# One-matmul feature projection of rotated keys and queries, an output projection split by halves over four banks, and a longer joint finish in the last round of the down product

### What is the reference?

```python
def rotate_half(x):
    x1, x2 = x[..., :64], x[..., 64:]
    return concatenate((-x2, x1), -1)

xn = layernorm(x)                                   # x: (4, 2048, 2048)
q, k, v = xn @ Wq.T + bq, xn @ Wk.T + bk, xn @ Wv.T + bv   # 16, 8, 8 heads of 128
q = q * cos + rotate_half(q) * sin                  # the same for k
def features(q):                                    # rand_matrix R: (64, 128)
    p = (q / norm(q)) @ R.T
    return concatenate([sin(p), cos(p)]) / sqrt(128)
# linear mixing of the heads of one token, with features(q), features(k), v
s = mixed @ Wo.T + bo
up = silu(xn @ W1.T) * (xn @ W3.T)                  # 8192 wide
g = silu(fwht(up) @ W2.T)
out = x + s * g
```

### What does the change do?

The turning takes one matmul. VectorE makes q sin in two operations of 64 partitions each, which write to the other half of the partitions, and then adds q cos and the swapped q sin; a new semaphore s_qm orders these three before the sum. The matrix RTS and its load are gone. In the output projection the loads and weight sums of column block 0 are taken in another order (first halves of k first), and the product S2T2 runs its k steps 0 to 3 on all four banks before steps 4 to 7. In the last round of the down product (P4) the bank-by-bank part begins at k step 24 and not 28.

```diff
-WO_SLOTS = (0, 1, 2, 3, 4, 5, 6, 7, 0, 1, 4, 5, 6, 7, 2, 3)
-WO_TILES = ((0, 0), (0, 1), (0, 2), (0, 3), (2, 0), (2, 1), (2, 2), (2, 3),
+WO_SLOTS = (0, 1, 2, 3, 4, 6, 5, 7, 0, 1, 4, 5, 6, 7, 2, 3)
+WO_TILES = ((0, 0), (0, 1), (0, 2), (0, 3), (2, 0), (2, 2), (2, 1), (2, 3),
...
@@ tensor_program @@
         def rotate(u):
             t.wait_ge(s_qs, u + 1)
...
-            t.matmul(P[6 + u % 2][:, :], RT[:, :], QC[u % 2][:, :], start=True, stop=False)
-            t.matmul(P[6 + u % 2][:, :], RTS[:, :], QS[u % 2][:, :], start=False, stop=True).then_inc(s_u, 1)
+            t.matmul(P[6 + u % 2][:, :], RT[:, :], QC[u % 2][:, :], start=True, stop=True).then_inc(s_u, 1)
...
-                t.wait_ge(s_ws, 4)
-                t.wait_ge(s_wt, wo_sum(cb, 2, 1))
+                if cb == 0:
+                    t.wait_ge(s_ws, 2)
+                    t.wait_ge(s_wt, wo_sum(0, 2, 0))
+                else:
+                    t.wait_ge(s_wt, wo_sum(1, 2, 1))
...
             for k in ks:
+                if cb == 0 and p == S2T2 and tt == 0 and k == 4:
+                    t.wait_ge(s_ws, 4)
+                    t.wait_ge(s_wt, wo_sum(0, 2, 1))
...
-                if cb == 1 or p not in (A, B):
+                if cb == 0 and p == S2T2:
+                    for ks in (range(4), range(4, 8)):
+                        for tt in range(4):
+                            wo_product(0, p, tt, ks)
+                elif cb == 1 or p not in (A, B):
...
         for r in range(7):
-            for kp in range(8 if r == P5 else 0, 28):
+            joint = 28 if r < P4 else 24
+            for kp in range(8 if r == P5 else 0, joint):
...
-            for kp in range(28, 32):
+            for kp in range(joint, 32):
                 ready(r, kp)
             for b in range(8):
-                for kp in range(28, 32):
+                for kp in range(joint, 32):
                     ins = down(r, kp, b)
...
@@ vector_program @@
         def rope_cos(u):
...
-            v.tensor_tensor(QC[u % 2][:, :], QB[u % 3][:, :], COS[:, c * 512:c * 512 + 512], op=ALU.mult)
+            v.tensor_tensor(QC[u % 2][:, :], QB[u % 3][:, :], COS[:, c * 512:c * 512 + 512], op=ALU.mult
+                            ).then_inc(s_qm, 1)
         def rope_sin(u):
             b, x, n, c = unit(u)
-            v.tensor_tensor(QS[u % 2][:, :], QB[u % 3][:, :], SIN[:, c * 512:c * 512 + 512],
-                            op=ALU.mult).then_inc(s_qs, 1)
+            for lo in (0, 64):
+                v.tensor_tensor(QS[u % 2][64 - lo:128 - lo, :], QB[u % 3][lo:lo + 64, :],
+                                SIN[lo:lo + 64, c * 512:c * 512 + 512], op=ALU.mult).then_inc(s_qm, 1)
+
+        def rope_sum(u):
+            v.wait_ge(s_qm, 3 * u + 3)
+            v.tensor_tensor(QC[u % 2][:, :], QC[u % 2][:, :], QS[u % 2][:, :], op=ALU.add).then_inc(s_qs, 1)
...
             for y in ys[:1]:
                 remain(y)
+            if 0 <= u < NUNIT:
+                rope_sum(u)
...
         row_sum(1, 0)
         row_sum(2, 0)
-        for i in range(2):
-            wo_weight_sum(0, 1, i)
+        wo_weight_sum(0, 1, 0)
+        wo_weight_sum(0, 2, 0)
         row_sum(1, 1)
         row_sum(2, 1)
-        for i in range(2):
-            wo_weight_sum(0, 2, i)
+        wo_weight_sum(0, 1, 1)
+        wo_weight_sum(0, 2, 1)
```

More of the change, by code:

```diff
@@ L180, in build_program @@
     RTD = din("RT2", [128, 128])
-    RTSD = din("RTSW", [128, 128])
     BANDD = din("BAND", [128, 256])
@@ L236, in build_program @@
     s_nm, s_rn, s_hi = sem("s_nm"), sem("s_rn"), sem("s_hi")
-    s_qs, s_u, s_ue = sem("s_qs"), sem("s_u"), sem("s_ue")
+    s_qm, s_qs, s_u, s_ue = sem("s_qm"), sem("s_qs"), sem("s_u"), sem("s_ue")
     s_p, s_t, s_r, s_sin = sem("s_p"), sem("s_t"), sem("s_r"), sem("s_sin")
@@ L304, in build_program @@
     RT = sb("RTs", [128, 128], BF16, actx)
-    RTS = sb("RTSs", [128, 128], BF16, actx)
     BAND = sb("BANDs", [128, 256], BF16, actx)
@@ L429, in build_program, with wo_raw @@
                     WO_OUT.append((cb, p, tt))
-    WO_RAW = {(0, A11B11): N_WO, (0, A12B21): N_WO + 2, (0, S3T3): N_WO + 4, (0, S4B22): N_WO + 6,
+    WO_RAW = {(0, A11B11): N_WO, (0, A12B21): N_WO + 2,
               (1, A11B11): N_WO + 8, (1, S3T3): N_WO + 10, (1, S4B22): N_WO + 12, (1, A12B21): N_WO + 14}
     WO_KEPT = {1: X1, 2: X2, 3: X3}
+    def wo_raw(cb, p, i):
+        if cb == 0 and p in (S3T3, S4B22):
+            return N_WO + 4 + (p == S4B22) + 2 * i
+        return WO_RAW[cb, p] + i
     def wo_bank(cb, p, tt):
@@ L450, in wo_sum @@
     def wo_sum(cb, k, i):
+        if cb == 0 and k < 3:
+            return 2 * i + k
         return 8 * cb + 2 * {1: 0, 2: 1, 3: 2, 4: 3}[k] + i + 1
@@ L679, in rotation_constants @@
             for dst, src in [(COS[:, 0:512], COSD[:, 0:512]), (SIN[:, 0:512], SIND[:, 0:512]),
-                             (BAND[:, :], BANDD.ap()), (RT[:, :], RTD.ap()), (RTS[:, :], RTSD.ap())]:
+                             (BAND[:, :], BANDD.ap()), (RT[:, :], RTD.ap())]:
                 g.dma_start(dst, src).then_inc(d_rot, 16)
@@ L885, in norm2 @@
             if u == 0:
-                t.wait_ge(d_rot, 80)
+                t.wait_ge(d_rot, 64)
             t.wait_ge(s_sq, u + 1)
@@ L996, in wo_product @@
                 if tt == 0 and k % 4 == 0 and p in (A11B11, A12B21, S4B22):
-                    t.wait_ge(*w_landed(WO_RAW[cb, p] + k // 4))
+                    t.wait_ge(*w_landed(wo_raw(cb, p, k // 4)))
                 ins = t.matmul(P[wo_bank(cb, p, tt)][:, :], wo_rows(p, k, tt), wo_weights(cb, p, k),
@@ L1180, in tensor_program @@
                     ins.then_inc(s_dq, 1)
-            for kp in range(28, 32):
+            for kp in range(joint, 32):
                 ready(r, kp)
             for b in range(8):
-                for kp in range(28, 32):
+                for kp in range(joint, 32):
                     ins = down(r, kp, b)
-                    if b == 7 and kp == 29:
+                    if b == 7 and kp % 2 == 1 and kp < 31:
                         ins.then_inc(s_dq, 1)
@@ L1448, in vector_program @@
         normalise(3)
-        v.wait_ge(d_rot, 80)
+        v.wait_ge(d_rot, 64)
         v.wait_ge(d_cst32, 32)
@@ L1555, in wo_weight_sum @@
             if k == 1:
-                v.wait_ge(*w_landed(WO_RAW[cb, A11B11] + i))
-                v.wait_ge(*w_landed(WO_RAW[cb, S3T3] + i))
+                v.wait_ge(*w_landed(wo_raw(cb, A11B11, i)))
+                v.wait_ge(*w_landed(wo_raw(cb, S3T3, i)))
                 if cb == 1:
@@ L1561, in wo_weight_sum @@
             elif k == 2:
-                v.wait_ge(*w_landed(WO_RAW[cb, S4B22] + i))
+                v.wait_ge(*w_landed(wo_raw(cb, S4B22, i)))
                 v.wait_ge(s_wt, wo_sum(cb, 1, i))
@@ L1570, in wo_weight_sum @@
             else:
-                v.wait_ge(*w_landed(WO_RAW[cb, A12B21] + i))
+                v.wait_ge(*w_landed(wo_raw(cb, A12B21, i)))
                 v.wait_ge(s_wp, WO_MADE[cb, A12B21, 3])
@@ L1889, in _host_common @@
     phase[64:, 1] = QUARTER
-    rts = np.concatenate([rt[64:], rt[:64]], axis=0)
     return {
@@ L1904, in _host_common @@
         "RT2": np.ascontiguousarray(np.concatenate([rt, rt], axis=1)),
-        "RTSW": np.ascontiguousarray(np.concatenate([rts, rts], axis=1)),
         "BAND": band,
```

### Where does the old version spend its time?

The page is one execution under the profiler, slowest core; times in us unless marked ns, Lnnn a source line. Parts: engine busy times, 40 slices in busy tenths (PEclk is TensorE's granted clock), DMA queues, the critical chain, the costliest instruction groups (busy, mean ns, idle before and its releaser), DMA issues.

```text
span 1621.7 us, 24446 instructions; the slowest of 8 cores (1608.9 to 1621.7 us)
## 1 busy us (share of the span) xinstructions
PE 1571.9 (97%) x7374; PEld 727.9 (45%) x7520; DVE 1030.7 (64%) x1684; ACT 480.1 (30%) x787; POOL 214.1 (13%) x391
## 2 busy tenths in 40 slices
PE   4999999989999999999999999999999999999998
PEld 2444444544444444444444444444444444444443
DVE  4577886877565765876658778786757970251222
ACT  2667673410133333333333333333331110100111
POOL 3211111301111111101101011001011112211110
PEclk9999999999999999999999999999999999999999
DMA  9888868499999999999999988987969999979994
GB/s 219 184 148 157 198 144 163 88 173 177 192 164 179 171 165 170 175 178 155 177 171 166 184 179 157 164 164 140 171 123 280 206 168 155 150 199 271 253 307 146
DMA packets 115646, 289.07 MB, mean 178 GB/s; under 512 B 18064, under 2 KB 32400, under 8 KB 109376
## 3 DMA queue, kind: packets, MB, share of 16 engines
q0 software_dynamic: 55472, 192.99, 68.7%
q1 hardware_dynamic: 55440, 93.46, 21.1%
q10 hardware_dynamic: 4608, 1.05, 0.3%
HBM read 386.22 MB, written 51.74 MB: 270 GB/s over the span
## 4 chain that ended last, share of the span: by engine, by line
PE 88%; DMA 6%; DVE 3%; issue 2%; ACT 1%; POOL 0%; DVEq 0%; SPq 0%; ACTq 0%; POOLq 0%
PE p L1098 47%; PE p L1120 23%; PE p L860 6%; PE p L998 5%; DMA BC<-RD 2%; PE p L1061 2%; PE p L876 1%; DMA RD<-NM 1%; DMA W<-WO 1%; DMA W<-WKQ 1%; DVE BN L1373 1%; DMA XT<-XATT 1%; DVE NM L1429 1%; PE p L897 1%; PE pt L843 0%
## 5 line engine op out<-in xcount | busy, mean ns | idle before, releaser
L1098 PE MATMUL p<-XNTF,W 128*128 128x512 bf16 x2007 | 464.7, 379 | 2.2
L1120 PE MATMUL p<-W,DT 128*128 128x512 bf16 x1756 | 385.4, 379 | 1.9
L1098 PEld LDWEIGHTS p<-XNTF,W 128*128 128x128 bf16 x2048 | 200.4, 98 | 241.6
L1120 PEld LDWEIGHTS p<-W,DT 128*128 128x128 bf16 x1792 | 175.3, 98 | 211.4 <-issue 0.2
L1098 PE MATMUL p<-XS,W 128*128 128x512 bf16 x1003 | 234.9, 379 | 1.1
L860 PE MATMUL p<-XNTA,W 128*128 128x512 bf16 x768 | 176.9, 384 | 2.0 <-ACT XNTA L1200 1.4
L723 POOL DMA_DIRECT2D W<-W x128 | 67.5, 528 | 659.2 <-PE p L1098 582.9
L1098 PEld LDWEIGHTS p<-XS,W 128*128 128x128 bf16 x1024 | 100.2, 98 | 120.8
L1690 DVE TENSOR_TENSOR SNX<-SNX,p 128x512 f32<-128x512 f32 x64 | 44.0, 688 | 130.1 <-PE p L1098 127.6
L1716 DVE TENSOR_TENSOR DT<-DT 128x1024 bf16<-128x1024 bf16 x160 | 110.5, 691 | 16.6 <-ACT DT L1286 6.5
L860 PEld LDWEIGHTS p<-XNTA,W 128*128 128x128 bf16 x768 | 75.1, 99 | 91.8 <-issue 7.5
(11 more groups left out here) (138 smaller groups left out, 1640.5 us busy)
## 6 DMA issues: line engine op xcount, KB each, us to landing
W<-W POOLq DMA_DIRECT2D x128, 512.0 KB, 9.9
W<-TD POOLq DMA_DIRECT2D x64, 512.0 KB, 9.2
PB<-W2U POOLq DMA_DIRECT2D x28, 1024.0 KB, 16.2
TD<-PB SPq DMA_DIRECT2D x28, 1024.0 KB, 19.7
W<-W2U POOLq DMA_DIRECT2D x48, 512.0 KB, 8.2
W<-WKQ POOLq DMA_DIRECT2D x24, 512.0 KB, 9.6
BC<-RD SPq DMA_DIRECT2D x48, 256.0 KB, 6.9
W<-WO POOLq DMA_DIRECT2D x16, 512.0 KB, 8.8
```

Of the source, the lines that this page charges most:

```text
L1098: ins = t.matmul(P[b][:, :], w, x_part(p, k), start=(k == 0 and p in (A11B11, S1T1)), stop=(k == 7), skip_group_check=True)
L1120: return t.matmul(P[DB[b]][:, :], stationary(r, kp, b // 2), w, start=(kp == 0 and r in (P5, P1, P2)), stop=(kp == 31), skip_group_check=True)
```

### How long did it take before?

| what | value |
|---|---|
| time, median of 3 runs | 1625.31 us (1624.86 to 1627.27) |
| the profiled execution's own time | 1623.27 us |
| its span, slowest core (core 0) | 1621.7 us |
| spans of the eight cores | 1608.9 to 1621.7 us |
| mean granted TensorE clock | 0.997 to 0.999 |
| TensorE busy | 1571.9 us, 97% |
| VectorE busy | 1030.7 us, 64% |
| ScalarE busy | 480.1 us, 30% |
| TensorE waiting on VectorE's normalised tiles (L1385), 20 to 240 us | 4.7 us in 3 waits |
| VectorE 128x512 bf16 product and the next operation behind it, start to start | 0.34 us |
| TensorE matmul of 128x512, start to start | 0.22 us |

### What happened to the run time?

Run time went up by 0.64%.

The kernel became slower: 1636.26 us (median of 4 runs, 1635.54 to 1637.17) against 1626.29 us, a ratio of 1.0064 with a 95% interval of 1.0046 to 1.0082. That is 10 us, inside the stated range of 1618 to 1639 us and on its slow side. In some executions the cores of one die show a lower granted clock and the kernel takes up to 20% longer; every median here is taken over the other executions, of the kernel before also, which was run again beside each group of experiments.

A forecast was written before the change was run, and what follows sets the result against it. In the projection units TensorE looked like the bound, but added work would make the rotation wait for VectorE. The terms 5 - 0.5 - 2.4 gave about +2 us, with a few for stalls 1628.5 us; range 1618 to 1639 us.

The forecast's parts named there:

- VectorE's 125.35 us and the added work no longer fit the stretch: 48 projection units: 149.8 us of VectorE work plus kept idle time make about 159 us, against 153 before.
- a third of VectorE's old idle time: Projection units: this share stays unusable, since VectorE stands 17.9 us in front of the broadcast norms.
- The early gain: First twelve projection units, where there are no phases yet: 2.6 us won.
- 0.34 us each, 0.68 us a unit: Projection units: two more bf16 VectorE operations a unit, 24.5 us over the 36 units of the stretch.
- +5 us: 48 projection units, net: 6 to 9 us lost where tile statistics run, 2.6 us won before.
- takes away 10.3 us: 48 projection units: one matmul of 0.22 us less a unit on TensorE, 10.3 us in all.
- the best case of 1613 us: Whole kernel: norm waits shrink by all that is added, 10 us won there, 3 elsewhere; faster had chance 0.28.
- about 0.5 us won: Output projection: the 4.14 us wait ahead of S2T2 mostly goes, but TensorE waits at the next product.
- stalls at a lower clock: Whole kernel: these may add a few us on top of about +2 us.
- about 2.4 us: End of kernel: the queue of tiles behind the last ScalarE operation shrinks by this much, banks coming 1.73 us apart.

### Why the prediction came out inside its range, and which terms were mis-sized

**What made the kernel slower.** The change takes one matmul of 0.22 us a unit off TensorE and puts 1.01 us a unit on VectorE. In the stretch where phases and tile statistics are made, VectorE, with its waits for the norms, stood so close behind TensorE that it became the pace. The last of the 48 units is turned 12.2 us later (mean of the cores). With the rotation alone put back, the kernel took 1623.35 us and turned the last unit at 249.6 us instead of 261.4 us. With the old rotation kept and 1.02 us a unit of VectorE work added that nobody waits for, it was turned at 264.2 us. VectorE's time is the cause, shown by its dose: with both matmuls kept, 0.66, 1.02 and 1.34 us a unit gave 8.1, 15.0 and 23.5 us.

**The step "VectorE's 125.35 us and the added work no longer fit the stretch" held.** The busy time of the stretch on the slowest core was 142.47 us for VectorE and 132.94 us for TensorE. The prediction kept a third of VectorE's old idle time, about 9 us, as not usable; 10.5 us were left idle on the slowest core, 4.1 to 8.4 us on the others. The early gain held too: 2.6 us were forecast for the first twelve units, and from the first turn to the 12th 2.5 us were won.

**The term "0.34 us each, 0.68 us a unit" was mis-sized, and it is the step that failed.** It measured 1.01 us. The prediction took the pair of half-height products to cost one more bf16 operation at the normal distance of 0.34 us. In the trace the two products and the operation behind them stand 0.45 us apart, and the first starts 0.12 us late. The stage was forecast at +5 us, from 2.6 us won and 6 to 9 us lost, and measured +12.2 us: from the 12th turn to the last the changed kernel lost 15.7 us. The forecast fits a unit of the size that it assumed: with the half-height pair alone, 0.66 us a unit more, and both matmuls, the last turn came 8.1 us later, and one matmul less was worth 1 to 4 us. The Trainium skill, page "VectorE: DVE Perf Modes", section "Two Vector instructions with no wait between them", states that an instruction whose input starts in another group of 32 partitions than what was last read from the same memory, or whose output in another than what was last written to it, starts only when all earlier VectorE instructions have finished. By that rule the two halves and the operation behind them are held; the trace agrees, with 0.45 against 0.34 us for bf16 products.

**The term "takes away 10.3 us" for the matmul was too large, and so was the best case of 1613 us.** The prediction counted all of the matmul's time, less what VectorE would take back. With the matmul left out and nothing added, the last turn came only 2.8 us earlier and the mean core's span fell by 4.0 us. The gain stood by the 16th turn, 3.7 us (0.8 us of it from the first turn on), and did not grow in the 32 units behind it, where VectorE has the phases to make as well. So TensorE keeping its pace and winning 10 us was not open in this kernel.

**The output projection: "about 0.5 us won" measured +2.4 us in the changed kernel and +0.8 us with the rotation put back.** The mechanism was right: the product S2T2 started 2.9 us earlier after the last values, and the wait came back one product later, since VectorE still had its unbroken row of sums and evictions to do. From the start of S2T2 to that next product it took 3.2 us longer, so that the next product started 0.3 us later than before; with the rotation put back it started 0.5 us earlier, just as forecast. The prediction named stalls at a lower clock as a few us on top but priced none, and here they turned the small gain into a loss. The new wait, 4.76 us on the slowest core, left TensorE at the lower level of 1.2 GHz for a part of the next 32 matmuls, a granted clock of 0.57 over 4 us, and they took 8.9 us where they took 6.9 us (means of the cores). On the four cores that waited 4.0 to 4.5 us before the change, that wait had cost clock too, in S2T2, whose 32 matmuls took 8.6 us on the slowest core; the change started it early. The Trainium skill, page "TensorE: Matmul & The Clock Gate", section "What's actually happening", states that the array runs at half rate after it has been idle and at full rate once it has been kept busy; the trace agrees, with 0.57 in the 4 us behind the idle stretch and 1.00 in the 4 us after those.

**The end: "about 2.4 us" won measured 2.3 us.** With eight steps of k a bank, the banks of the last round end 1.73 us apart against 1.2 us of VectorE a tile, and no queue is left: the last VectorE operation ends 2.16 us behind the last matmul, where it was 4.50 us.

So the sum of +5, -0.5 and -2.4 stands against +12.2, +2.4 and -2.3 in the means of the cores, with 0.8 us more in between. The forecast of 1628.5 us was 8 us too low. Most of that lies in the 48 units, where the stage cost 7 us more than forecast; the time stayed inside the range because the range is 10 us wide on either side, not because the terms had their size.

### What carries over to other kernels?

To move work from the engine with the highest busy share to another, add up the other's starts over one period of the pipeline, with its waits for latency chains, not its average share; here 0.22 us of TensorE a unit wasn't worth 1.01 us of VectorE. Price an operation cut in two by partitions as two operations or more: here a half of 64 partitions ran 0.42 us, as long as the full one, and stood 0.45 us and not 0.34 us ahead of the next. And an early start of one product in an in-order chain pays only if what the next product waits for comes earlier too.

### What did the runs show of the hardware that was not expected?

- Two bf16 products of 64x512 that write to the other half of the partitions take 0.90 us from the first's start to the next operation's, and the first starts 0.12 us late; one of 128x512 takes 0.34 us. Half the partitions saved nothing.
- VectorE work that nobody waits for costs at least as much as work in the chain: 1.02 us a unit on scratch data moved the last turn by 15.0 us with two matmuls and by 13.7 us with one, where the changed kernel, with 1.01 us in the chain and one matmul, moved it by 12.2 us.
- A TensorE wait of 4.76 us was followed by 32 matmuls in 8.4 us instead of 6.9, so that the wait cost 1.5 us more than its length. On the four cores of the same kernel that waited 3.0 us there, they took 8.4 to 8.6 us.
